# Graph attention with residual layer norm: the residual x is added by GpSimd-issued accumulating DMAs

### What is the reference?

```python
Wh = x @ W                                     # (8, 2048, 512)
e = leaky(s_i[:, :, None] + s_j[:, None, :])   # s_i = Wh @ a1, s_j = Wh @ a2, alpha 0.2
e = where(adj > 0, e, -9e15)
attention = softmax(e, axis=1)
h_prime = leaky(attention @ Wh)
out = layernorm(x + h_prime, axis=-1)          # eps 1e-5
```

### Which lines change?

The tensor_tensor of GpSimd that adds a tile of x from the ring to `acc` is replaced by a DMA issued from GpSimd that reads the tile of x from HBM and adds it to `acc` in place. It is issued once ScalarE has rectified the tile, at the same place in GpSimd's order. VectorE's bn_stats waits for the DMA of its tile. SyncE no longer loads x for the ends, and the ring is filled for the row sums alone, once those of the batch before are done.

```diff
-                    if b > 0:
-                        wait(sp, resid_done, b - 1, STEPS, 0)
+                wait(sp, sums_vec, b, 2 * STEPS, 0)
+                wait(sp, sums_act, b, STEPS, 0)
...
-            def load_resid(b, t):
...
-                sp.dma_start(x_ring[:, t % RING, :], x_rows[b, t, :, :]).then_inc(xres_in[t % RING], 16)
...
+            def add_x(b, t):
+
+                wait(pool, hleaky_done, b, STEPS, t + 1)
+                nc.gpsimd.dma_start(acc[:, t, :], x_rows[b, t, :, :], accum_op=ALU.add).then_inc(xres_in[t], 16)
+
...
                     for t in ENDS[e]:
-
-                        wait(pool, hleaky_done, b, STEPS, t + 1)
-                        wait(pool, xres_in[t % RING], b, 16 * STEPS // RING, 16 * (t // RING + 1))
-                        nc.gpsimd.tensor_tensor(acc[:, t, :], acc[:, t, :], x_ring[:, t % RING, :], ALU.add).then_inc(resid_done, 1)
+                        add_x(b, t)
...
-                    n = t - 1
-                    wait(pool, hleaky_done, B - 1, STEPS, n + 1)
-                    wait(pool, xres_in[n % RING], B - 1, 16 * STEPS // RING, 16 * (n // RING + 1))
-                    nc.gpsimd.tensor_tensor(acc[:, n, :], acc[:, n, :], x_ring[:, n % RING, :], ALU.add).then_inc(resid_done, 1)
+                    add_x(B - 1, t - 1)
...
-                    wait(dve, resid_done, b, STEPS, t + 1)
+                    wait(dve, xres_in[t], b, 16, 16)
...
-                    wait(dve, resid_done, B - 1, STEPS, n + 1)
+                    wait(dve, xres_in[n], B - 1, 16, 16)
```

More of the change, by code:

```diff
@@ L157, in graph_attention_resnorm @@
         xstat_in = [sem(f"xstat_in{k}") for k in range(RING)]
-        xres_in = [sem(f"xres_in{k}") for k in range(RING)]
+        xres_in = [sem(f"xres_in{k}") for k in range(STEPS)]
         stored = [sem(f"stored{k}") for k in range(len(ENDS))]
@@ L194, in graph_attention_resnorm @@
         hleaky_done = sem("hleaky_done")
-        resid_done = sem("resid_done")
         bn_part = sem("bn_part")
@@ L217, in graph_attention_resnorm @@
         block = ctx.enter_context(nc.Block())
-        LEAD = {s.name: 1 for s in (hleaky_done, main_done, bn_done, rstd_part, norm_done, resid_done,
-                                    parts_turned)}
+        LEAD = {s.name: 1 for s in (hleaky_done, main_done, bn_done, rstd_part, norm_done, parts_turned)}
         LEAD.update({s.name: 16 for s in stored})
@@ L335, in step @@
                         load_stat(b + 1, t)
[L336 to L339, removed]
                 e = ends(b, l, 2)
@@ L366, in _ @@
             for t in range(STEPS + RING):
-                if t < STEPS:
-                    load_resid(B - 1, t)
                 if t >= RING and t % 2:
@@ L380, in _ @@
         def _(pool):
-            lead(pool, rstd_part, resid_done)
+            lead(pool, rstd_part)
             nc.gpsimd.memset(ident[:, :], 0.0).then_inc(const_made, 1)
```

### What did one profiled run look like?

One profiled execution on the slowest core, in us unless ns is written; L12 is line 12 of the kernel. 1 busy time (PEld: TensorE's weight loads), 2 busy tenths in 40 slices (PEclk: granted clock), 3 DMA queues, 4 the chain that ended last, 5 costly groups with the idle time before them and its releaser, 6 DMA issues.

```text
span 1795.2 us, 24109 instructions
## 1 busy us (share of the span) xinstructions
PE 1701.2 (95%) x7766; PEld 758.0 (42%) x7766; DVE 1508.0 (84%) x2309; ACT 1268.1 (71%) x1595; POOL 545.9 (30%) x517
## 2 busy tenths in 40 slices
PE   2499999999999999999999999999999999999996
PEld 0144444444444444443444444444444444444443
DVE  8879979699897988979798897979979798896744
ACT  4787668866697757967679665886668866697524
POOL 3001107321272104712046120651117320271007
PEclk9999999999999999999999999999999999999998
DMA  6997778887698777998679877798778886698324
GB/s 196 268 237 211 184 204 216 255 216 183 188 257 245 207 174 197 263 226 214 172 215 259 225 205 179 218 254 226 178 204 224 248 214 173 193 257 225 85 47 153
DMA packets 613806, 372.30 MB, mean 207 GB/s; under 512 B 416432, under 2 KB 547504, under 8 KB 613680
## 3 DMA queue, kind: packets, MB, share of 16 engines
q1 hardware_dynamic: 613680, 370.76, 77.3%
HBM read 236.45 MB, written 33.55 MB: 150 GB/s over the span
## 4 chain that ended last, share of the span: by engine, by line
PE 60%; DVE 13%; issue 9%; DMA 7%; ACT 6%; SPq 3%; POOL 2%; DVEq 0%; ACTq 0%; POOLq 0%
PE main L712 15%; PE main L713 15%; PE main L714 15%; PE proj L691 13%; DMA xt<-x_parts 3%; DVE prob_lo L901 2%; ACT acc L579 2%; DVE acc L951 2%; DVE junk_d L805 2%; DMA x_ring<-in_x 2%; DVE score L890 1%; POOL part_of L406 1%; DMA out_y<-acc 1%; SPq L308 1%; DVE mask L930 1%
## 5 line engine op out<-in xcount | busy, mean ns | idle before, releaser
L712 PE MATMUL main<-val_hi,prob_hi 128*128 128x512 f16 x2032 | 772.8, 380 | 0.1
L713 PE MATMUL main<-val_lo,prob_hi 128*128 128x512 f16 x2032 | 771.8, 380 | 0.0
L714 PE MATMUL main<-val_hi,prob_lo 128*128 128x512 f16 x2032 | 771.7, 380 | 0.0
L691 PE MATMUL proj<-w_hi,xt 128*128 128x512 f16 x1024 | 326.7, 380 | 20.1 <-DMA xt<-x_parts 20.1
L901 DVE TENSOR_TENSOR prob_lo<-score,prob_hi 128x2048 f16<-128x2048 f32 x124 | 283.6, 2287 | 52.5 <-ACT prob_hi L541 52.5
L951 DVE TENSOR_TENSOR acc<-main,acc 128x512 f32<-128x512 f32 x384 | 261.0, 680 | 72.3 <-PE main L714 71.9
L712 PEld LDWEIGHTS main<-val_hi,prob_hi 128*128 128x128 f16 x2032 | 199.0, 98 | 242.6 <-issue 8.8
L714 PEld LDWEIGHTS main<-val_hi,prob_lo 128*128 128x128 f16 x2032 | 199.2, 98 | 241.2 <-issue 2.5
L713 PEld LDWEIGHTS main<-val_lo,prob_hi 128*128 128x128 f16 x2032 | 199.2, 98 | 233.1 <-issue 1.7
L890 DVE CUSTOM_DVE_ANT_0 score<-mask_t,score 128x2048 f32<-128x2048 bf16 x124 | 286.3, 2309 | 0.3 <-issue 0.3
L541 ACT ACTIVATE prob_hi<-score 128x2048 f16<-128x2048 f32 x124 | 235.9, 1902 | 68.2 <-PE main L714 68.2
(11 more groups left out here) (98 smaller groups left out, 1390.8 us busy)
## 6 DMA issues: line engine op xcount, KB each, us to landing
adj_sb<-in_adj SPq DMA_DIRECT2D x256, 512.0 KB, 4.7
x_ring<-in_x SPq DMA_DIRECT2D x240, 256.0 KB, 5.2
x_sb<-in_x SPq DMA_DIRECT2D x128, 256.0 KB, 5.3
out_y<-acc SPq DMA_DIRECT2D x28, 768.0 KB, 3.9
out_y<-acc SPq DMA_DIRECT2D x22, 512.0 KB, 3.0
prob_hi<-in_x SPq DMA_DIRECT2D x4, 1024.0 KB, 10.7
mask_t<-mask SPq DMA_TRANSPOSE x256, 3.3
xt<-x_parts SPq DMA_TRANSPOSE x128, 3.8
```

The source lines that it names most:

```text
L691: last = nc.tensor.matmul(proj[:, :], xt[:, pt % 2, side, k * P:(k + 1) * P], r_[:, k, :], start=(k == 0 and n == 0), stop=(k == KT - 1 an ...
L712: nc.tensor.matmul(main[k][:, :], ph, val_hi[:, first + j, :], start=(j == 0), stop=False)
L713: nc.tensor.matmul(main[k][:, :], ph, val_lo[:, first + j, :], start=False, stop=False)
L714: last = nc.tensor.matmul(main[k][:, :], pl, val_hi[:, first + j, :], start=False, stop=(j == GT - 1))
```

### How long did it take before?

| what | value |
|---|---|
| time, median of 3 | 1797.19 us (1796.57 to 1800.47) |
| the profiled execution: its time, its span | 1797.01 us, 1795.2 us |
| TensorE (PE) busy | 1701.2 us, 95% |
| VectorE (DVE) busy | 1508.0 us, 84% |
| ScalarE (ACT) busy | 1268.1 us, 71% |
| GpSimd (POOL) busy | 545.9 us, 30% |
| GpSimd's adds of x, 112 of the ends in the pipeline (L422) | 177.3 us, 1607 ns each |
| TensorE's projection, idle before it until x is transposed (L691) | 20.1 us |
| VectorE's bn_stats of three tiles at 1606.15 us (L958) | 1.87 us |
| VectorE's cast of the mask at 1600.94 us, and at 1603.30 us | 0.69 us, 1.69 us |
| a load into the ring of x, issue to landing, median of the run | 5.2 us |
| TensorE's last product ends, last instruction ends | about 1758 us, about 1792 us |

### What was expected?

The prediction took TensorE, 95% busy, as the bound, and after its last product the last batch's ends, paced by GpSimd. Sum: 1797 + 14 (seven batch ends) + 12 (last ends) = 1823 us, 8 times in 10 between 1797 and 1865 us.

### What happened to the run time?

Slower: a run takes 4.1% more time than it did.

The changed kernel takes 1870.81 us (median, 1865.59 to 1875.43) against 1797.81 us before: the ratio is 1.0406, with a 95% interval of 1.0381 to 1.0432. It is 73 us slower.

The account below looks back on a forecast made before the run.

Parts of the forecast that it names:

- The last ends: Ends of the last batch: 3.5 us a tile instead of 2.76 us of GpSimd, adding 12 us over 16 tiles.
- A bundle's length: At a batch's end, issues and landing for a bundle of three take 8.3 us instead of 5.07 us of adds.
- The growth of a turn by about 2 us: Loop at a batch's end: after 1.3 us of slack, about 2 us more in each of two or three tight bundles.
- The step that failed: Seven batch ends: 2 us on the path for each, 14 us in all.
- a gain for VectorE: At a batch's end VectorE regains 1 us where the mask's cast no longer meets GpSimd's adds.
- The rival of the prediction: Last ends keep pace with 2.5 us landings, VectorE shortens batch ends by about 1 us each: 1789 us; faster, chance 0.15.

### Why was the prediction wrong?

The forecast was a slowdown to 1823 us, with a range up to 1865 us. The kernel took 1870.8 us. The direction was right and the size was not.

**The main cause.** At each batch's end an accumulating DMA stands inside a loop: GpSimd makes scale and offset of a bundle of tiles, only then issues the DMAs of the next, VectorE waits for their landing to take moments, and GpSimd waits for the moments. A turn of it took 14.8 us where it had taken 12.7 us. The store and, behind it in SyncE's queue, the next transpose of x come later by it, and TensorE stood 60.6 us for transposed x instead of 20.1 us. With the accumulating DMAs replaced by plain copies in the same place (which leaves the attention's part out of the output) the kernel took 1820.8 us, so 50 of the 73 us are due to accumulating. With copies issued one step earlier as well, outside that loop, it took 1803.9 us, so another 17 us are due to the place, and 6 us are left. The accumulating DMA issued in 1226 ns instead of the copy's 629 ns (medians), landed in 6.1 us instead of 4.8 us, and took 26.3 us of DMA engine time instead of 12.5 us.

**The last ends.** The prediction paired two tiles in one round of issue, landing, statistics, scale and offset, got 3.5 us a tile and 12 us in all. The trace has 3.49 us a tile and 12.5 us, and with the last batch's ends put back to GpSimd's arithmetic the kernel took 1855.4 us, 15 us less by the medians. This term held in its parts too: issue and landing were put at 1.2 + 3.2 = 4.4 us, and the landing, which is counted from the start of the issue, was 4.3 us.

**A bundle's length.** It was put at 8.3 us, 3 us for three issues and 5.3 us for a landing as of a plain load. The trace shows 8.7 us from the first issue to the last landing. That the two are near is luck: the third issue began 1.3 us after the first, and its landing took 7.4 us. The growth of a turn by about 2 us was right on average, 1.9 us over the five turns of one batch's end.

**The step that failed** is "I put 2 us on the path for each of seven batch ends: 14 us". It measured 8.0 us each, 56 us together. First, the prediction took only two or three turns of a batch's end to be tight, and all five grew. At the end of the third batch the starts of GpSimd's scale (vareps) came at 696.66, 710.27, 723.88, 735.64, 748.37 and 760.83 us before, and at 714.70, 728.75, 743.92, 758.38, 774.66 and 788.35 us after. The turns grew by 0.4, 1.6, 2.7, 3.6 and 1.2 us, together 9.5 us. Secondly, two or three turns of 2 us are 4 to 6 us by the prediction's own count, and it put 2 us, taking off a gain for VectorE, whose casts no longer meet GpSimd's arithmetic. The relief is real: VectorE's casts fell from 821 to 681 ns on average, 36 us less in total. It did not show as time gained, since even with early plain copies the kernel took 1803.9 us against 1796.1 us, but no run isolates it. The Trainium skill, "SBUF — State Buffer", section "SBUF: two separate sides", says that a VectorE instruction that uses the pair of ports shared with GpSimd and a GpSimd instruction take the pair in turn, the loser waiting for the whole instruction; the shorter casts agree with it.

**The rival of the prediction**, a landing of 2.5 us that leaves the pace alone, did not happen: the shortest landing of an accumulating DMA in the changed kernel was 3.9 us.

**What was not thought of** is that the batch's end holds a second loop, tight in places before: transpose of x, projection, rectifying, normalising, store, and the next transpose behind that store in SyncE's queue. It binds once the DMAs leave the loop of the moments: accumulating DMAs issued early gave 1875.6 us, with the transposes of x landing in 6.9 to 7.7 us at one batch's end, and with the transpose put ahead of the store besides 1822.8 us. In the changed kernel the chain of waits at the third batch's end runs through the loop of the moments for four turns, and not through the transposes; at each of the seven ends it passes GpSimd's scale two to five times, and the landing of a transpose of x at most once. With the transpose put ahead of the store there, the kernel got slower, 1906.8 us, as the transposes then met the accumulating DMAs, and both took up to about 12 us to land in one bundle.

**What stays open** is how the 50 us of accumulating divide between the longer issue and landing of the DMA itself and its slowing of other transfers. No run held one while changing the other. The transposes of x were hardly slowed in the changed kernel: at the third batch's end they landed in 4.4 us (median), against 4.7 us before. ScalarE's waits for the stores' landing, however, were 45.4 us, against 36.8 us with plain copies in the same place.

### What carries over to other kernels?

A DMA that replaces an engine's instruction trades a duration for a latency. Count the latency for every turn of each loop that passes through it, and count the turns in the trace rather than taking one turn for all. Moving a dear transfer out of one loop helps only if no second loop of nearly the same length stands beside it, and cutting each alone is not enough to see it: here the two single cuts gave no gain (1875.6 and 1906.8 us) and both together gave 48 us (1822.8 us). An accumulating DMA took 2.1 times a copy's DMA engine time here.

### What did the runs show of the hardware?

- An accumulating DMA of 128 rows of 2 KB took 144 packets, 26.3 engine-us and 1226 ns of GpSimd to issue. A plain copy of the same shape from the same engine took 80 packets, 12.5 engine-us and 629 ns. Three in a row kept GpSimd 3.24 us, against 1.85 us for copies.
- Accumulating DMAs and transposes in flight together landed later, though they are issued by different engines. At the end of the first batch the transposes of x landed in 7.0 us (median) with accumulating DMAs issued early and in 5.1 us with plain ones in the same place. With a transpose issued amid a bundle's accumulating DMAs these landed in up to 12.4 us and the transpose in 12.1 us; in the changed kernel, where it is not, such a bundle landed in up to 7.9 us. The Trainium skill, "DMA: Bandwidth & Descriptors", section "Issuing engines are not separate DMA queues", says that DMAs of all issuing engines run on the same 16 DMA engines and interleave, which these landings agree with.
- TensorE's clock fell after a short stand. In the kernel with the early accumulating DMAs TensorE stood 2.60 us for the transposed x, and the twelve matmuls of the projection then took 4.46 us, as against 2.59 us for the projection at 714.00 us. The windows of that kernel (us busy of each engine, then granted clock, DMA share, GB/s):

```profile
745.00:756.00 11.00, 9.17 (x43) 3.95 (x41) 9.91 (x16) 9.94 (x12) 7.49 (x7) 1.00 1.05 236
756.00:762.00 6.00, 5.22 (x17) 2.08 (x18) 0.20 (x1) 1.96 (x5) 0.00 (x0) 0.72 1.05 287
762.00:773.00 11.00, 9.59 (x45) 4.13 (x43) 9.34 (x14) 10.97 (x15) 7.28 (x7) 1.00 0.85 179
```

The granted clock over the middle stretch is 0.72, part of it at the lower level of 1.2 GHz, and 1.00 again in the next. The lost 1.9 us of the projection lie on the second loop, so this stand cost more than its own length.
